# A four-layer tower on one core: products of constants in TensorE's waits, and scores on 64 rows per head

## The diff under test

A helper `hold(j, n)` issues n products of the 128 x 128 float32 identity with itself into bank j of chain 0; nothing reads the results. It is called at thirteen places of a pass, ahead of a wait of TensorE, with 20, 14, 22, 18, 3, 12, 7, 7, 11, 4, 34, 22 and 6 products, 180 a pass. One small product of the first attention moves from bank 3 to bank 2. In the sixteen-head attention, the scores contract over the 64 partitions of their own head alone, and the loops over tiles and heads change places in `scores` (for all attentions), so that the two heads follow each other.

```diff
--- before.py
+++ after.py
@@ -425,8 +425,14 @@
             pe.wait_ge(consts, 8)
             pe.wait_ge(late, LATE)
 
-            def features(name, src, width=D):
+            def hold(j, n):
+
+                for _ in range(n):
+                    mm(bank(0, j)[:, 0:P], ident, ident)
+
+            def features(name, src, width=D, rest=0, busy=0):
                 n = TURN[name]
+                hold(rest, busy)
                 for c in CH:
                     pe.wait_ge(rows_ready, nth(n, c))
                     for t in TILES:
@@ -448,8 +454,8 @@
                 bl = blocks(full)
 
                 def scores(s, c):
-                    for e in range(heads):
-                        for t in TILES:
+                    for t in TILES:
+                        for e in range(heads):
                             at, wd = (0 if t == 0 else (T if full else P)), (T if full or t == 1 else P)
                             last = mm(bank(c, e)[:, at:at + wd], q(s, c, e, t), k(s, c, e)[:, 0:wd],
                                       start=True, stop=(mask is None))
@@ -498,6 +504,7 @@
 
             with pe.Fori(0, PASSES) as i:
 
+                hold(1, 20)
                 for c in CH:
                     pe.wait_ge(hotT_ready, c + 1)
                     pe.wait_ge(hot_ready, c + 1)
@@ -513,13 +520,14 @@
                     pe.wait_ge(a0_pen, c + 1)
                     for t in TILES:
                         for j in TILES:
-                            mm(bank(c, 3)[:, t * D:(t + 1) * D], allow[:, j, t * P:(t + 1) * P], hot[c][:, j, :],
+                            mm(bank(c, 2)[:, T + t * D:T + (t + 1) * D], allow[:, j, t * P:(t + 1) * P], hot[c][:, j, :],
                                start=(j == 0), stop=(j == 1))
                     for t in TILES:
 
                         last = mm(bank(c, t).rearrange("p (h v) -> p h v", h=8), penT[c][:, t * P:(t + 1) * P],
                                   ident_b[0:D, 0:D].unsqueeze(1).to_broadcast([D, 8, D]), start=False, stop=True)
                     last.then_inc(a0_scores, 1)
+                hold(3, 14)
                 for c in CH:
                     pe.wait_ge(a0_probs, c + 1)
                     for t in TILES:
@@ -538,9 +546,10 @@
                 features("L0_attn_out", [att[c][:, :, 0:D] for c in CH])
                 project(TURN["L0_attn_out"], xT, w("L0_Wo"))
 
-                features("L0_ffn_in", xn)
+                features("L0_ffn_in", xn, busy=22)
                 project(TURN["L0_ffn_in"], xT, wide("L0_gate"))
                 lat = w("lattice").rearrange("p (e o) -> p e o", o=D)
+                hold(3, 18)
                 for x in range(17):
                     if x < 16:
                         for c in CH:
@@ -585,11 +594,13 @@
                     last.then_inc(q_proj, 1)
 
                 def turn_q(t, c):
-                    pe.wait_ge(q_roped, nth(t, c))
                     if t == 0:
                         pe.wait_ge(qk_ready, nth(0, c))
                     else:
                         pe.wait_ge(qT_ready, nth(0, c))
+                    if c == 0:
+                        hold(3, 12 if t else 3)
+                    pe.wait_ge(q_roped, nth(t, c))
                     for hp in range(8):
                         last = turn(ps[:, 4 * c + 2 + hp // 4, (hp % 4) * P:(hp % 4 + 1) * P],
                                     att[c][:, t, hp * P:(hp + 1) * P])
@@ -607,8 +618,8 @@
                 for c in CH:
                     turn_q(1, c)
                 attention(STEP["L1"], 8, qT_ready, 1,
-                          lambda s, c, e, t: qT[c][:, s, t * P:(t + 1) * P],
-                          lambda s, c, e: kT[c][:, e, :],
+                          lambda s, c, e, t: qT[c][D * e:D * e + D, s, t * P:(t + 1) * P],
+                          lambda s, c, e: kT[c][D * e:D * e + D, e, :],
                           lambda s, c, e, kt_: vv[c][:, kt_, :], 2, False, None, D)
                 for t in TILES:
                     for c in CH:
@@ -627,7 +638,7 @@
                                       w("L1_wo")[:, hp * D:(hp + 1) * D], start=(hp == 0), stop=(hp == 7))
                         last.then_inc(ao_rows, 1)
 
-                features("L1_ffn_in", xn)
+                features("L1_ffn_in", xn, rest=3, busy=7)
                 project(TURN["L1_ffn_in"], xT, wide("L1_router"))
                 for c in CH:
                     for t in TILES:
@@ -650,7 +661,7 @@
                                   start=False, stop=True)
                     last.then_inc(ao_rows, 1)
 
-                features("L2_attn_in", xn)
+                features("L2_attn_in", xn, busy=7)
                 for c in CH:
                     pe.wait_ge(feat_ready, nth(TURN["L2_attn_in"], c))
                     mm(bank(c, 2)[0:D, 0:T], wide("L2_Wqcomp"), xT[c][:])
@@ -672,12 +683,13 @@
                           lambda s, c, e: pT[c][0:D, T:2 * T], lambda s, c, e, kt_: vv[c][:, kt_, :],
                           1, False, causal, D)
 
-                features("L2_ffn_in", [xd[c][:].rearrange("p t a d -> p t (a d)") for c in CH], P)
+                features("L2_ffn_in", [xd[c][:].rearrange("p t a d -> p t (a d)") for c in CH], P, busy=11)
                 for c in CH:
                     pe.wait_ge(feat_ready, nth(TURN["L2_ffn_in"], c))
                     for t in TILES:
                         last = mm(bank(c, 2)[:, t * 8:(t + 1) * 8], xT2[c][0:D, t * P:(t + 1) * P], w("L2_gate"))
                     last.then_inc(proj_ready, 1)
+                hold(0, 4)
                 for c in CH:
                     pe.wait_ge(f2_hot, c + 1)
                     mm(bank(c, 2)[:, 32:40], tri_b[:], mb[c][:, 0, :])
@@ -711,7 +723,7 @@
                                       start=(m == 0), stop=(m == 1))
                     last.then_inc(f2_y, 1)
 
-                features("L3_attn_in", xn)
+                features("L3_attn_in", xn, rest=3, busy=34)
                 for c in CH:
                     pe.wait_ge(feat_ready, nth(TURN["L3_attn_in"], c))
                     mm(bank(c, 2)[0:D, 0:T], wide("L3_Wq"), xT[c][:])
@@ -723,7 +735,7 @@
                           lambda s, c, e: pT[c][0:D, T:2 * T], lambda s, c, e, kt_: vv[c][:, kt_, :],
                           1, True, None, D)
 
-                features("L3_qkv_in", xc)
+                features("L3_qkv_in", xc, busy=22)
                 project(TURN["L3_qkv_in"], xT, wide("L3_wqkv"))
                 for c in CH:
                     pe.wait_ge(qk_rows, nth(2, c))
@@ -737,7 +749,7 @@
                           lambda s, c, e, kt_: kk[c][:, kt_, 96 + 16 * s:112 + 16 * s], 2, False, causal, 16)
                 features("L3_attn_out", [att[c][:, :, 0:D] for c in CH])
                 project(TURN["L3_attn_out"], xT, wide("L3_wo"))
-                features("L3_moe_in", xc)
+                features("L3_moe_in", xc, busy=6)
                 project(TURN["L3_moe_in"], xT, wide("L3_router"))
                 w13 = wide("L3_w13").rearrange("p (e f) -> p e f", e=8)
                 for x in range(16):
@@ -1217,7 +1229,7 @@
                     done(v.tensor_copy(xn[c][:], g[:, :, 1, :]))
                 for c in CH:
                     dve.wait_ge(a0_exp, c + 1)
-                    v.tensor_tensor(sm[c][:], sm[c][:], bcast_mid(tv(bank(c, 3)[:, 0:P]), 8),
+                    v.tensor_tensor(sm[c][:], sm[c][:], bcast_mid(tv(bank(c, 2)[:, T:T + P]), 8),
                                     ALU.mult).then_inc(a0_probs, 1)
                 for c in CH:
                     dve.wait_ge(a0_av, c + 1)
```

## The program it belongs to

```python
h = tok(input_ids)                                  # tables over a vocabulary of 64
h += attn0(layernorm(h), edge_index)                # 8 heads of 8, masked by edges
h += lattice_ffn(layernorm(h))                      # top 6 of 64 experts, then a layer norm
h += attn1(layernorm(h))                            # 16 query heads, 1 key/value head:
    # q = rmsnorm(rope(x @ wq.T)); k = rmsnorm(rope(x @ wk.T))
    # mask = (cols <= rows) & (rows - cols <= 128)
    # scores = einsum('bqgtd,bqgsd->bqgts', q, k) / sqrt(64); softmax; @ v; @ wo.T
h += routed_ffn1(layernorm(h))                      # best of 32 experts, 64 -> 16 -> 64
h += attn2(layernorm(h)); h += capacity_ffn2(layernorm(h))   # 1 causal head; 8 experts
h += attn3(layernorm(h)); h += block3(layernorm(h)) # 1 full head; 4-head attention and 8 experts
return h
```

## The kernel as it stood

| | before |
|---|---|
| time, median of 3 runs | 1546.51 us (1545.77 to 1549.17) |
| profiled execution: time, span | 1552.27 us, 1550.3 us |
| mean granted clock of TensorE | 0.791 |
| TensorE matmul busy | 1209.5 us (78%), 7305 instructions |
| TensorE weight load busy | 931.9 us (60%) |
| VectorE busy | 833.7 us (54%) |
| ScalarE busy | 543.0 us (35%) |
| GpSimd busy | 161.6 us (10%) |
| chain of waits, by engine | PE 65%, DVE 24%, issue 4%, POOL 3%, ACT 3% |

### Profiler output for the unedited kernel

The page is one execution under the profiler, slowest core; times in us unless marked ns, Lnnn a source line. Parts: engine busy times, 40 slices in busy tenths (PEclk is TensorE's granted clock), DMA queues, the critical chain, the costliest instruction groups (busy, mean ns, idle before and its releaser), DMA issues.

```text
span 1550.3 us, 20177 instructions
## 1 busy us (share of the span) xinstructions
PE 1209.5 (78%) x7305; PEld 931.9 (60%) x7305; DVE 833.7 (54%) x2968; ACT 543.0 (35%) x1427; POOL 161.6 (10%) x159
## 2 busy tenths in 40 slices
PE   2767879885886969877786769977797787988588
PEld 2546569653764749744665648854575665965376
DVE  5865586324355588343363668434354658632435
ACT  0012268211431439321432428520342226821143
POOL 1000140001000050000000032000100014000100
PEclk9866889865696989957687889977578689986569
DMA  6000000000000000000000000000000000000000
GB/s 168 1 1 1 1 1 1 1 1 0 1 2 1 1 0 1 1 1 0 1 1 2 2 0 1 1 0 1 1 1 2 1 1 1 1 1 1 0 1 14
DMA packets 3607, 8.39 MB, mean 5 GB/s; under 512 B 2658, under 2 KB 2979, under 8 KB 3180
## 3 DMA queue, kind: packets, MB, share of 16 engines
q1 hardware_dynamic: 3500, 7.02, 1.8%
HBM read 6.50 MB, written 0.52 MB: 5 GB/s over the span
## 4 chain that ended last, share of the span: by engine, by line
PE 65%; DVE 24%; issue 4%; POOL 3%; ACT 3%; DMA 1%; DVEq 0%; SPq 0%; POOLq 0%
PE ps L360 49%; PE ps L364 16%; POOL rstd L317 3%; DVE sm L1487 2%; ACT pr L812 2%; DVE parts L1060 1%; DVE qT L1491 1%; DVE mx L1167 1%; DVE att L1491 1%; DVE att L1280 1%; DVE qT L975 1%; DVE xn L1096 1%; DMA pack_early<-in_early 1%; DVE qT L973 1%; DVE kk L1299 1%
## 5 line engine op out<-in xcount | busy, mean ns | idle before, releaser
L360 PE MATMUL ps<-pack_late,xT 128*128 128x340 f32 (+6 forms) x608 | 200.3, 494 | 4.5 <-DVE sm L1282 4.3
L317 POOL TENSOR_TENSOR rstd<-st,half 128x2 f32<-128x2 f32 x96 | 68.4, 729 | 1232.8 <-DVE st L1067 1073.1
L360 PEld LDWEIGHTS ps<-pack_late,xT 128*128 128x128 f32 (+1 forms) x608 | 130.8, 264 | 72.5 <-issue 34.5
L812 ACT ACTIVATE pr<-zb,nb,exs 128x128 f32<-128x128 f32 (+1 forms) x256 | 136.9, 537 | 31.7 <-DVE nb L1173 31.7
L787 ACT ACTIVATE xT<-ps 64x256 f32<-64x256 f32 (+1 forms) x80 | 30.3, 378 | 333.3 <-PE ps L364 333.1
L360 PE MATMUL ps<-vv,prT 128*128 128x64 f32 x880 | 117.4, 289 | 0.0
L360 PEld LDWEIGHTS ps<-vv,prT 128*128 128x128 f32 x880 | 115.3, 210 | 0.2
L364 PE MATMUL ps<-pack_early,xn 128*64 128x128 f32 x80 | 25.4, 421 | 103.6 <-DVE xn L1096 103.1
L360 PE MATMUL ps<-kT,qT 128*128 128x128 f32 (+1 forms) x512 | 101.2, 344 | 4.6 <-DVE nb L1173 4.5
L1255 DVE TENSOR_TENSOR zb<-xn,prob 128x512 f32<-128x512 f32 x128 | 82.1, 688 | 38.8 <-PE ps L364 38.4
L364 PE MATMUL ps<-pack_early,pr 128*128 128x128 f32 x536 | 88.8, 300 | 16.5 <-ACT pr L812 13.7
(11 more groups left out here) (273 smaller groups left out, 2215.6 us busy)
## 6 DMA issues: line engine op xcount, KB each, us to landing
pack_late<-in_late SPq DMA_DIRECT2D x1, 2752.0 KB
pack_late<-in_late SPq DMA_DIRECT2D x1, 1116.5 KB
pack_early<-in_early SPq DMA_DIRECT2D x1, 704.5 KB
pack_early<-in_early SPq DMA_DIRECT2D x1, 544.0 KB
att<-in_ids SPq DMA_DIRECT2D x1, 512.0 KB
tower_out<-pack_early SPq DMA_DIRECT2D x1, 512.0 KB, 3.8
vecs<-in_vecs SPq DMA_DIRECT2D x1, 224.0 KB
pack_late<-in_late SPq DMA_DIRECT2D x1, 186.9 KB
```

The lines of the kernel that those rows point to most:

```text
L317: nc.gpsimd.tensor_tensor(rstd[c][:, 0:2], st[c][:, 2, 0:2], half[:, 0:1].to_broadcast([P, 2]), ALU.pow).then_inc(rstd_ready, 1)
L360: return nc.tensor.matmul(o, l, r, start=start, stop=stop, **k)
L812: last = a(pr[c][:, x:x + wd], src, ACT.Exp, bias=nb[c][:, 2 * t + e:2 * t + e + 1], scale=scale(s, c, e, t), accum_out=rs[c][:, s % 2, 2 ...
```

## Forecast, written ahead of the run

The prediction took TensorE, half of the time at half speed, to bound the kernel. From 1546 us it took 110 for the clock, added 16 for the products' price and took 12 for the heads: 1440 us, range 1395 to 1495.

## On the chip

Change in run time: -5.0%.

| | before | changed |
|---|---|---|
| time, median | 1547.84 us (4 runs) | 1469.84 us (4 runs, 1463.96 to 1475.52) |
| ratio, 95% interval | | 0.9495 (0.9453 to 0.9537) |
| profiled execution: time, span | 1552.27 us, 1550.3 us | 1468.32 us, 1466.3 us |
| mean granted clock | 0.791 | 0.901 |

The kernel is 78 us faster; 1440 us was forecast, with a range of 1395 to 1495.

A forecast was written before the change was run, and what follows sets the result against it.

The forecast's parts named there:

- What the clock returns: TensorE's half-clock work, 92 us a pass: at most 46 us could return; 60% taken, 28 us a pass, 110 us in four.
- How the clock comes back: After TensorE's waits: clock falls within a few microseconds of idleness and returns about 4 us after TensorE works on.
- What the products cost: 180 constant products a pass, 0.26 us each, 47 us in waits of some 57; overruns cost 4 us a pass, 16 in all.
- What the heads give: Sixteen-head attention, scores on 64 rows: ScalarE's cadence allows about a tenth of roughly 50 us; 3 us a pass taken, 12 us.
- The way to slower: Clock doesn't rise under constant products; every hold overruns its wait, 37 us a pass, about 1680 us; chance of slower 0.05.

## Afterwards

### Why the prediction came out as it did

The main cause of the 78 us is that TensorE keeps its full clock where it used to fall to half in its waits. The mean granted clock rose from 0.791 to 0.901, and with the constant products alone, the scores left as they were, the kernel took 1500.14 us, 47 us less. A single group in front of the last layer's attention, 34 products in a wait of 8.5 us, took 13 us off, and the time went where the clock was kept: the stage behind that wait fell from 23.7 to 19.2 us a pass, and in the last three passes no other stage moved by more than 0.6 us. The remaining 31 us come with the 64-row scores, 19 of them in the sixteen-head attention itself.

The forecast was 1440 us, the time is 1469.84 us, inside the range. The mechanism was right in the main: filled waits keep the clock, and ScalarE limits the heads. How the clock comes back was read wrongly, each term of the sum was of the wrong size, and two errors partly cancel. The clock less the price of the products was to give 94 us and gave 47; the heads were to give 12 and gave 31. With the heads at 12 the time would have been about 1487 us, near the end of the range (1495), so how well the total fits is in part luck.

**What the clock returns (110 us forecast).** The forecast took TensorE's work at half clock, 92 us a pass, called half of it (46 us) the most that could come back, and took 60%. As time of TensorE that was good: without the constant products its busy time fell from 1209.5 to 1311.0 - 214.9 = 1096.1 us, by 113 us. As time of the kernel it was too much. TensorE's time outside real work (idle or on constants) rose by 66 us, and the span fell by 47. This table is worked out from the pages of the profiled executions:

| us | span | TensorE's real work | rest of the span |
|---|---|---|---|
| before | 1550.3 | 1209.5 | 340.8 |
| products alone | 1502.9 | 1096.1 | 406.8 |
| changed (both) | 1466.3 | 1054.6 | 411.7 |
| changed, no opening products | 1460.9 | 1072.0 | 388.9 |
| changed, half the products | 1526.7 | 1155.4 | 371.3 |

**How the clock comes back.** The forecast read from windows of 2 us that the clock returns about 4 us after TensorE works on. That reading failed at one of the longest waits. Ahead of the last layer's attention TensorE of the kernel before waits 8.5 us, and after it the clock stayed at half for 35 us, though for the first 18 of them TensorE idled for no more than 0.6 us at a time. With the 64-row scores in the old order of loops and no constant product the same code had its clock back 5.3 us after the same wait, and the stage took 19.9 us in place of 23.7. What a wait costs is thus not fixed by its length and the code behind it; the moment at which it falls and the work before it differ too, and no run parts the two. The difference is 3.9 us, where the 34 products gain 4.5 us in this stage. With them the stage was 19.2 us in all four passes of the old kernel, without them 23.7 in all four.

**What the products cost (16 us forecast).** It is about 42 us. With the constant products alone, TensorE's time between the same two real products (idle or on constants) grew by 42 us at the thirteen places over the four passes: 25 at the pass start, 17 at the others. From one product to the next are 0.22 us at full clock, near the forecast's 0.26, and 0.43 at half. The forecast said that some groups would start low and overrun by 4 us a pass. The largest overrun it had not seen: the 20 products at a pass start can't begin before the pass is opened, run partly at half clock (0.32 us each in the last pass) and end 5.4 us after the rows they precede are ready. Five more groups last longer than the wait that stood there; in the third pass of the changed kernel 7.8 us against 5.8, 7.4 against 5.9, 3.3 against 2.6, 3.9 against 3.3, and 2.9 against 2.35. An overrun is not all loss, as it also brings the clock back for the work behind. Without the 20 opening products the kernel took 1460.21 us: the end of a pass was 5.2 us shorter and its start 2.1 us longer. Of the other 24 of the 66 us, 13 are idle time that grew at places without a group, in many small waits. TensorE comes there earlier and the other engines do not; that reason is argued, not tried. In the last 11 a real product ran beside a constant one, and the subtraction counts them as constants.

**What the heads give (12 us forecast).** The limit was named rightly. The step of the attention fell from 3.31 to 2.95 us, and ScalarE is now busy 12.00 of 12 us in it. The score products of a step, kernel before and then changed (two steps each):

```profile
955.46 1.53 PE L360 MATMUL ps<-kT,qT 128*128 128x128 f32 x8
...
958.77 1.53 PE L360 MATMUL ps<-kT,qT 128*128 128x128 f32 x8
```

```profile
904.99 0.93 PE L360 MATMUL ps<-kT,qT 64*128 64x128 f32 x8
...
907.93 0.93 PE L360 MATMUL ps<-kT,qT 64*128 64x128 f32 x8
```

Eight instructions in 0.93 us in place of 1.53: the two heads overlap. The Trainium skill, TensorE: Matmul & The Clock Gate, section "Why this matters for your kernels", says that products over few rows whose operands lie on different partitions land in different row groups and run at the same time; the trace agrees.

The size was off twice. The stage gave 4.7 us a pass beside the constant products, where 3 were taken; the forecast's own tenth of some 50 us would have been 5. And the rest depends on the clock. With the scores on 64 rows and no constant products the kernel took 1537.56 us, only 7 us less: the attention stage won 3.2 us a pass and the stage behind it, at half clock for some 10 us in place of 7, lost 3.0; in the profiled execution the saving that is left lies in the first pass. On top of the constant products the same edit is worth 78 - 47 = 31 us. The two halves of the change are not additive: 47 + 7 = 54, measured 78.

**The way to slower (1680 us: the clock doesn't rise under constant products)** did not come about. The 22 products ahead of the lattice part show the clock rising under them; in the third pass of the changed kernel they run from 802.77 to 810.55 us, and these are windows of that time:

```profile
805.00:807.00 2.00, 2.00 (x12) 2.00 (x11) 1.80 (x12) 0.00 (x0) 1.04 (x2) 0.50 0.00 0
807.00:809.00 2.00, 2.00 (x14) 2.00 (x14) 1.20 (x10) 0.00 (x0) 1.36 (x2) 0.67 0.00 0
809.00:811.00 2.00, 2.00 (x18) 1.73 (x17) 0.44 (x2) 0.19 (x1) 0.00 (x0) 1.00 0.00 0
```

The Trainium skill, TensorE: Matmul & The Clock Gate, section "Part 1: The HAM clock gate (the "warmup" mystery)", says that the array's clock is gated to half or passed in full by how busy the array has lately been; the trace agrees, and products that nobody reads count as work.

That a wait filled by half keeps half of the gain did not hold either. With every group cut to half the kernel took 1530.25 us. In the 8.5 us wait ahead of the last layer's attention TensorE worked 4 us, idled 4.81 us, and lost the clock about 0.3 us after the real work had begun (0.90 in the window to 1070, so half speed for its last 0.4 us); that stage was as long as with an empty wait, 23.7 us, in three passes of four.

What stays open: what decides whether the clock is back 5 us or 35 us after the same wait, or 7 or 10 us after the wait of 2.6 us ahead of layer 1's feed-forward. It is not the kernel, as with the 64-row scores and no constant product the first pass has the short case there (a stage of 19.5 us) and the other three the long one (21.9). No run moved the work in time and changed nothing else. How the 31 us of the heads beside the constant products split between the faster stage (about 19 us) and the clock of later stages rests on profiled executions only.

### What to carry to other kernels

Price a filler (a group of constant products in a wait) by three numbers: TensorE's busy time at half clock, the share of it on which the end hangs (here 113 us for TensorE became 47 us for the kernel), and for each wait its length at both speeds of the filler. Fill a wait nearly to its end: here half of every filler kept 17 of 78 us, and 7 of these are what the 64-row scores give alone. Judge an edit by its stages and by every pass, as the same stage can be 2 to 4 us longer or shorter with the clock alone. Look where the filler is issued, too: behind a barrier it starts after the idle time it was meant for.

### What was unexpected in the hardware

- The granted clock makes the times of edits depend on each other: the 64-row scores are worth 7 us alone and 31 us beside the fillers.
- The clock can fall after TensorE has resumed: after 4.81 us of idleness it was still 1.00, and it fell some 0.3 us into the work.
- The same work after the same wait can have its full clock back after 5 us or after 35: the last layer's attention takes 19.9 or 23.7 us, and both occur in one kernel (64-row scores, no constant product).
- With 64 rows per head the order of the loops made no difference, although only the middle two of four products in the old order belong to different heads: the eight score instructions of a step take 0.93 us either way, and the two heads' first instructions start 14 ns apart in the old order and 7 ns in the new.
